# The last tile's 74 rows moved as 64 rows and 10 rows

### What does this kernel compute?

```python
# layer 0
support = x @ weight
return (1.0 - ts) * support + ts * (adj @ support)
# layer 1: attention with nucleus (top-p) selection and two propagation steps with the adjacency
# layer 2: eight heads; logits take a bias made of adj, then softmax, then P @ V @ Wout
# layer 3: a graph attention over the nonzero entries of adj, mixed by two gates with adj @ (h @ W_g) + b_g
```

### What was edited?

Five transfers of the last tile's 74 rows become two each, of rows 0 to 63 and 64 to 73: the loads of x and of the adjacency, the reload of the bias, the reload of the transposed adjacency, and the store of the result. Counts of the semaphores that they raise go up by 16 for each added transfer. The stores of the transposed adjacency and of the bias, and the 74 rows that are spilled after layer 0 and read back, stay as they are.

```diff
+        LAST_ROWS = ((0, 64), (64, RL))
+
         @block.sync
         def _(sp):
             ...
             sp.wait_ge(s_x_pad, 1)
-            sp.dma_start(x[0:RL, TL, :], x_in[TL * P:N, :]).then_inc(s_x_in[2], 16)
+            for r0, r1 in LAST_ROWS:
+                sp.dma_start(x[r0:r1, TL, :], x_in[TL * P + r0:TL * P + r1, :]).then_inc(s_x_in[2], 16)
             ...
-            sp.dma_start(rows_b[0:RL, TL, :], adj[TL * P:N, :]).then_inc(s_adj_in[2], 16)
+            for r0, r1 in LAST_ROWS:
+                sp.dma_start(rows_b[r0:r1, TL, :], adj[TL * P + r0:TL * P + r1, :]).then_inc(s_adj_in[2], 16)
             ...
-            sp.dma_start(bias[0:RL, TL, :], bias_dram[TL * P:N, :]).then_inc(s_adj_again, 16)
+            for r0, r1 in LAST_ROWS:
+                sp.dma_start(bias[r0:r1, TL, :], bias_dram[TL * P + r0:TL * P + r1, :]).then_inc(s_adj_again, 16)
             ...
             def load_adjT(k):
-                sp.dma_start(adjT3[0:ROWS[k], k, :],
-                             adjT_dram[k * P:k * P + ROWS[k], :]).then_inc(s_adjT_back[k], 16)
+                for r0, r1 in ((0, P),) if k < TL else LAST_ROWS:
+                    sp.dma_start(adjT3[r0:r1, k, :],
+                                 adjT_dram[k * P + r0:k * P + r1, :]).then_inc(s_adjT_back[k], 16)
             ...
-                sp.dma_start(out[t * P:t * P + ROWS[t], :], x[0:ROWS[t], t, :]).then_inc(s_out, 16)
-            sp.wait_ge(s_out, 16 * T)
+                for r0, r1 in ((0, P),) if t < TL else LAST_ROWS:
+                    sp.dma_start(out[t * P + r0:t * P + r1, :], x[r0:r1, t, :]).then_inc(s_out, 16)
+            sp.wait_ge(s_out, 16 * (T + 1))
         ...
-                pe.wait_ge(s_adj_in[b], 16 if b < 2 else 32)
+                pe.wait_ge(s_adj_in[b], 16 if b < 2 else 48)
         ...
-                pe.wait_ge(s_adjT_back[k], 16)
+                pe.wait_ge(s_adjT_back[k], 16 if k < TL else 32)
         ...
-                    norm_var(s_x_in[b + 1], (16, 32)[b], QUAD_TILES[b + 1])
+                    norm_var(s_x_in[b + 1], (16, 48)[b], QUAD_TILES[b + 1])
         ...
-            dve.wait_ge(s_adj_in[2], 32)
+            dve.wait_ge(s_adj_in[2], 48)
         ...
-            dve.wait_ge(s_adj_again, 32)
+            dve.wait_ge(s_adj_again, 48)
         ...
-                dve.wait_ge(s_adjT_back[k], 16)
+                dve.wait_ge(s_adjT_back[k], 16 if k < TL else 32)
```

### What does the profiler show before the change?

How to read it: one execution, slowest core, us unless ns; L and a number is a source line. 1 busy time by engine, 2 the same in 40 slices (tenths; PEclk the granted TensorE clock), 3 DMA queues, 4 the chain that set the end, 5 groups by cost and what they waited for, 6 DMA issues and landing times.

```text
span 1789.0 us, 25014 instructions
## 1 busy us (share of the span) xinstructions
PE 1503.8 (84%) x10173; PEld 1160.4 (65%) x10173; DVE 1148.8 (64%) x1969; ACT 835.0 (47%) x1253; POOL 143.8 (8%) x127
## 2 busy tenths in 40 slices
PE   5998696999930037679999999999999999998998
PEld 5843384865720036566877868677796877866887
DVE  5658997416999989866556564655646556465571
ACT  4746652737887045544344343444434344344220
POOL 5910010010100003300000000000000000000001
PEclk9998898999975569889999999999999999999999
DMA  8520000000050001105425263452524525296000
GB/s 302 215 91 1 0 1 1 1 0 1 0 232 11 0 1 47 53 1 94 86 52 101 36 111 61 71 108 34 104 44 91 89 48 105 32 202 153 0 7 26
DMA packets 269381, 116.71 MB, mean 65 GB/s; under 512 B 248615, under 2 KB 260377, under 8 KB 268501
## 3 DMA queue, kind: packets, MB, share of 16 engines
q1 hardware_dynamic: 269268, 115.14, 28.3%
HBM read 36.39 MB, written 17.44 MB: 30 GB/s over the span
## 4 chain that ended last, share of the span: by engine, by line
PE 65%; DVE 16%; ACT 10%; issue 7%; DMA 2%; DVEq 0%; SPq 0%; POOL 0%; POOLq 0%; ACTq 0%
PE psum L739 28%; PE psum L805 17%; PE psum L554 9%; ACT psum L961 6%; PE psum L560 4%; PE psum L654 3%; DVE slot_p L1405 2%; DVE small L1408 2%; DVE slot_u L1511 2%; PE psum L629 2%; DMA slot_b<-in_adj 2%; DVE slot_b L1526 1%; PE psum L614 1%; DVE slot_p L1454 1%; DVE slot_k L1513 1%
## 5 line engine op out<-in xcount | busy, mean ns | idle before, releaser
L805 PE MATMUL psum<-slot_h,slot_p 128*128 128x256 f16 (+2 forms) x2904 | 330.5, 272 | 1.4 <-DMA slot_p<-slot_r 0.7
L739 PE MATMUL psum<-slot_k,slot_v 128*128 128x512 f16 (+2 forms) x1584 | 318.0, 355 | 12.7 <-DVE slot_b L1643 6.9
L805 PEld LDWEIGHTS psum<-slot_h,slot_p 128*128 128x128 f16 (+2 forms) x2904 | 286.1, 99 | 36.3 <-DVE slot_x L1652 1.0
L739 PEld LDWEIGHTS psum<-slot_k,slot_v 128*128 128x128 f16 (+1 forms) x1584 | 156.6, 99 | 156.5 <-DVE slot_b L1643 8.2
L1155 ACT ACTIVATE psum<-psum,small 128x1354 f32<-128x1354 f32 (+1 forms) x88 | 119.9, 1362 | 271.7 <-DVE small L1628 271.7
L1367 DVE SCALAR_TENSOR_TENSOR slot_p<-slot_b,small 128x1354 f32<-128x1354 f32 x126 | 201.0, 1659 | 2.7 <-DVE small L1352 2.7
L961 ACT ACTIVATE psum<-slot_b,small 128x1354 f32<-128x1354 f32 (+1 forms) x122 | 168.0, 1377 | 37.8 <-DVEq L1362 37.8
L739 PE MATMUL psum<-slot_t,slot_b 128*128 128x170 f16 x2304 | 176.1, 238 | 2.5 <-DVE slot_t L1595 2.5
L739 PEld LDWEIGHTS psum<-slot_t,slot_b 128*128 128x128 f16 x2304 | 173.5, 98 | 3.2 <-DVE slot_t L1595 2.8
L1624 DVE CUSTOM_DVE_ANT_0 psum<-psum,slot_a 128x1354 f32<-128x1354 f32 (+1 forms) x88 | 138.2, 1571 | 37.2 <-PE psum L739 37.1
L674 PE MATMUL psum<-ident,small 128*1 128x128 f32 x4 | 1.2, 395 | 138.3 <-DVE small L1463 128.5
(11 more groups left out here) (230 smaller groups left out, 2481.3 us busy)
## 6 DMA issues: line engine op xcount, KB each, us to landing
slot_a<-bias SPq DMA_DIRECT2D x1, 6770.0 KB
slot_b<-adj_transposed SPq DMA_DIRECT2D x10, 677.0 KB, 5.1
slot_b<-in_adj SPq DMA_DIRECT2D x2, 2708.0 KB, 15.6
bias<-slot_u SPq DMA_DIRECT2D x8, 677.0 KB, 5.8
adj_transposed<-slot_a SPq DMA_DIRECT2D x2, 2560.0 KB
slot_w<-in_L_gnn_Wout SPq DMA_DIRECT2D x8, 256.0 KB, 3.2
adj_transposed<-slot_a SPq DMA_DIRECT2D x1, 1650.0 KB
slot_u<-in_L_gnn_U SPq DMA_DIRECT2D x6, 256.0 KB, 4.0
```

Of the source, the lines that this page charges most:

```text
L739: last = nc.tensor.matmul(dst, lhs(pl), rhs(pr), start=(first and n == 0 and m == 0), stop=(final and n == len(pieces) - 1 and m == len(PA ...
L805: last = nc.tensor.matmul(dst, pT2[n % 2][0:ROWS[k], part, k, 0:ROWS[i]], vw[0:ROWS[k], other, k, :], start=(part == HI and k == 0 and oth ...
```

### How fast was the old version?

| | before |
|---|---|
| median of 3 runs | 1790.93 us (1789.36 to 1792.21) |
| profiled execution, its time | 1790.77 us |
| profiled execution, its span | 1789.0 us |
| TensorE matmul busy | 1503.8 us, 84% of the span |
| VectorE busy | 1148.8 us, 64% |
| ScalarE busy | 835.0 us, 47% |
| GpSimd busy | 143.8 us, 8% |
| DMA, all queues | 116.71 MB, mean 65 GB/s |

### Did it help?

New time over old: 0.9952, so close to no change.

The kernel with the change takes 1782.09 us (median of 5 runs, 1781.71 to 1782.94) against 1790.93 us before: a ratio of 0.9952, 95% interval 0.9937 to 0.9966. The profiled execution took 1781.79 us with a span of 1780.0 us, 9.0 us less than the span of before.

The account below looks back on a forecast made before the run. The prediction took the wait for the adjacency, then TensorE's work, to bound the kernel. Gains of 6.1 (idle), 2 (transposes) and 0.5 us (last store) sum to 8.6 us, giving 1782.3 us, range 1779.5 to 1786.5.

Parts of the forecast that it names:

- Two engines, 391 KB in 7.3 us: Load of the adjacency's last 74 rows: laid on two of 16 DMA engines, draining alone at 54 to 61 GB/s.
- The landing near 26.5 us once split: Adjacency's load as 64 and 10 rows: lands near 26.5 us, before TensorE has finished the first two groups.
- The idle stretch, sized at 6.1 us: TensorE waiting for the adjacency before the last column group's transposes: this idle time goes, 6.1 us gained.
- the sum: Predicted gain of the whole change: 6.1 + 2 + 0.5 = 8.6 us.
- The transposes at full clock, sized at 2 us: Last column group's 33 transposes: 5.93 us at half clock, 3.1 at full; evictions bind some, so 2 us gained.
- From there the gain should stay: After the transposes: work to layer 0's end is TensorE's and later stages follow it, so the gain stays.
- No gain from the reloads of the bias and of the transposed adjacency: Both reloads are used long after they land, so splitting them gains nothing.
- The last store, sized at 0.5 us: Store of the result's last 74 KB, on one or two engines: perhaps 0.5 us gained after the extra issue.
- The strongest way to a slower end: Two-engine stretch stays, added transfers hold the issuing queue 2.28 us each; one on the path: 1793 us; chance of slower 0.03.
- The milder one: Small weights queued behind the adjacency land late, keeping part of the gap: some 4 us gain left; no separate chance given.

### Why was the prediction right?

The main cause: in the kernel before, the loads of 74 rows ran on two of the core's 16 DMA engines. The adjacency's last 74 rows (391 KB) therefore landed 7.8 us behind the last full tiles (33.54 us after 25.75), with a DMA share of 0.13 and 54 GB/s from 26 to 28 us, while TensorE stood idle for 6.16 us; when it resumed, its granted clock was 0.50, the lower of its two levels (1.2 GHz in place of 2.4). With this load and the load of x in 64 and 10 rows they landed 6.98 us earlier, at 26.56 us. That the row counts do it, and not the number of transfers, is shown by two other cuts of the same bytes: 37 and 37 rows ran on one engine (a share of 0.07, 27 GB/s), the adjacency landed at 39.75 us and the kernel took 1796.81 us; 60 and 14 rows landed it at 26.62 us, and the kernel took 1781.70 us against 1782.09 for 64 and 10.

The Trainium skill, page "DMA: Bandwidth & Descriptors", section "Why a DMA increments its semaphore by 16 and not by 1", states the rule: a transfer takes the largest number of engines up to 16 that divides the size of its slowest dimension on both sides. By it 74 = 2 x 37 rows take two engines, 64 take 16, 10 take 10, 37 take one, 60 take 15 and 14 take 14. The traces agree: besides the shares of 0.13 for 74 rows and 0.07 for 37, the steps by which the landing parts raise their semaphore are 2 for 74 rows, 26 for 64 and 10, 29 for 60 and 14, and 2 for 37 and 37. The same section says that the lowest-numbered engines are taken. That the two parts of 37 rows landed one after the other, 8.07 us apart, and that two of 16 engines ran 1.3 us late in every group of the adjacency behind x's 74 rows, agrees with it, though no trace here numbers the engines.

Point by point:

- Two engines, 391 KB in 7.3 us: right, by the two steps of the semaphore and by the 7.8 us. The landing near 26.5 us once split was foreseen for the split of the adjacency's load, and came about, at 26.56 us, only because the load of x was split with it: with the adjacency's load split alone it landed at 29.28 us, and the kernel took 1785.82 us.
- The idle stretch, sized at 6.1 us: the transposes of the last group started 6.98 us earlier. The split of the adjacency's load alone gave 4.26 us of this, and that of x, which had no term in the sum, the other 2.72. The 74 rows of x (74 KB) were on two engines too, ahead of the adjacency. With everything split but the adjacency's load, the transposes started 1.37 us earlier than before, and the two earlier groups were done sooner as well: TensorE worked 0.28 us of the stretch from 26 to 28 us there, and 1.42 us before. So the split of x is worth 1.4 us there while the adjacency is whole, and 2.7 us once it is split. Why it is worth more then stays open; in that one trace a third engine ran as late as the two that carry x's rows.
- The transposes at full clock, sized at 2 us: 2.53 us (5.93 to 3.40). The granted clock was 1.00 throughout, and TensorE stopped for 0.73 us ahead of them, not for 6.16. With the adjacency's load split alone it stopped for 1.96 us, the granted clock was 0.50 from 30 to 32 us, and the transposes took 5.02 us, a gain of 0.91.
- "From there the gain should stay": it stayed to the end of layer 0, 9.52 us. Then 1.38 us were lost in layer 1's first projections, 10.72 us in place of 9.34, where the granted clock was 0.77 from 100 to 106 us and had been 1.00 in the like stretch before. This was not foreseen.
- No gain from the reloads of the bias and of the transposed adjacency: right, as far as the traces tell. No engine waits for either reload before or after, and the lead was 8.0 us at the start of layer 2's long products and 8.2 us at the last product of layer 3. No run has these reloads split alone.
- The last store, sized at 0.5 us: the lead grew from 8.2 us at the last product to 9.0 us at the end, so about 0.8 us.

The sum was 8.6 us, the medians differ by 1790.93 - 1782.09 = 8.84 us. The mechanism was right; that the number is so close is luck. For the adjacency's load the sum had 6.1 + 2 = 8.1 us. Split alone, it brought layer 0's big product forward by 51.07 - 45.90 = 5.17 us, so it was sized 2.9 us too high. The load of x, put at nothing without a word, brought the product forward by another 4.35 us. The two errors leave 1.4 us too little, and the clock lost in layer 1 took back 1.38 us.

The strongest way to a slower end, that the tail is not this transfer's layout and the added issues hold the queue, did not come about: two issues held it for 2.94 us in place of 2.28, and the chain went through the landing all the same. The milder one, that small weights behind the adjacency keep part of the gap, did not either: the chain goes through the adjacency's own landing. Where part of the gap did stay, with the adjacency's load split alone, splitting x removed it.

### What carries over to other kernels?

Where a profile has a stretch with a DMA share of one or two sixteenths just ahead of a wait, look at the row counts of the transfers that are still on the way: a ragged last tile may run on very few engines, and cutting it into two counts with large divisors up to 16 costs one more issue. Cut every such transfer ahead of the wait, and not only the last: with the adjacency's load alone cut the kernel took 1785.82 us, with x's too, and the three others, 1782.09 us. Price it by what waits for that transfer: here the adjacency's and x's loads ahead of the first product gave nearly all, the result's store at the end 0.8 us, and the reloads, for which no engine waited, gave nothing that shows. The count of rows matters, not the count of transfers, and a poor cut (37 and 37) is worse than none.

### What did the runs show that was not expected?

Behind a transfer on few engines the queue was held longer at the next issues. In the kernel before, the issue of the 512-byte load behind the 74 rows took 8.09 us; with 64 and 10 rows it took 0.59 us; with 37 and 37 rows the two issues themselves took 9.28 us and the next 7.86 us. Few engines are not the only cause of long issues: in the changed kernel the two 64 KB weight loads a little later took 6.24 us together. The row of before, on the timeline of SyncE's queue:

```profile
8.59 8.09 SPq L360 DMA_DIRECT2D small<-in_L_gnn_t  x1
```

The granted clock behind short stops of TensorE is not the same in each kernel's trace (one execution each). Layer 1's first projections begin 5.9 us after layer 0's product both before and after; in between TensorE does 22 transposes and stands still for 0.6, 2.0 and 0.6 us. The projections took 9.34 us before and with all but the adjacency split, 10.72 us after, and 11.04 us in the other three kernels. The windows of that stretch, before and then after:

```profile
109.00:115.00 6.00, 5.55 (x15) 2.82 (x16) 1.72 (x4) 1.95 (x4) 2.77 (x5) 1.00 0.47 160
```

```profile
100.00:106.00 6.00, 6.00 (x13) 2.90 (x14) 1.03 (x2) 1.19 (x2) 2.24 (x4) 0.77 0.64 217
```

The last product of layer 3 begins behind a stop of 2.12 us in each of them. It took 48.12 us before and after, 48.11 us with all but the adjacency split, and 49.8 us in the other three; with 60 and 14 rows the granted clock was 0.66 in its first 5 us. The windows of after, and then of the kernel with 60 and 14 rows, show that stretch:

```profile
1722.00:1727.00 5.00, 4.79 (x22) 4.20 (x23) 3.05 (x12) 0.00 (x0) 0.00 (x0) 1.00 0.00 0
```

```profile
1721.00:1726.00 5.00, 5.00 (x16) 4.07 (x17) 2.69 (x11) 0.00 (x0) 0.00 (x0) 0.66 0.00 0
```

Such differences, 1.4 to 1.7 us each in two places, come behind stops of the same lengths. One trace of each kernel does not tell whether the cut of the rows has a part in them. What decides between the two clocks there stays open.
